# Attention keys turned by one transpose per sequence and regrouped through memory

**Trace summary.** The page is one execution under the profiler, slowest core; times in us unless marked ns, Lnnn a source line. Parts: engine busy times, 40 slices in busy tenths (PEclk is TensorE's granted clock), DMA queues, the critical chain, the costliest instruction groups (busy, mean ns, idle before and its releaser), DMA issues.

```text
span 1298.6 us, 19119 instructions
## 1 busy us (share of the span) xinstructions
PE 1222.6 (94%) x6224; PEld 627.4 (48%) x6224; DVE 818.1 (63%) x1422; ACT 628.3 (48%) x1122; POOL 294.8 (23%) x405
## 2 busy tenths in 40 slices
PE   3777999999999999999999999999999999999998
PEld 1443545545454454545445454544545455454543
DVE  4574666666666766666666666667666666665532
ACT  1444455454545545354454545545454554545332
POOL 3232213131221313131131212213122231311100
PEclk9787999999999999999999999999999999999999
DMA  8875624326252442525334252433525343251000
GB/s 221 175 164 74 154 83 139 114 83 172 64 154 83 127 126 74 173 65 154 90 110 143 68 163 73 147 106 98 149 71 150 88 131 114 95 150 42 1 33 33
DMA packets 91329, 144.66 MB, mean 111 GB/s; under 512 B 12768, under 2 KB 24032, under 8 KB 91232
## 3 DMA queue, kind: packets, MB, share of 16 engines
q1 hardware_dynamic: 87968, 140.30, 36.2%
q0 software_dynamic: 3264, 3.15, 3.0%
HBM read 85.20 MB, written 50.33 MB: 104 GB/s over the span
## 4 chain that ended last, share of the span: by engine, by line
PE 42%; issue 35%; POOL 12%; DVE 7%; DMA 2%; SPq 1%; ACT 1%; DVEq 0%; POOLq 0%; ACTq 0%
PE bank L642 11%; PE bank L684 11%; PE bank L676 9%; POOL x_t L325 6%; POOL attn_lo L317 4%; DVE act_raw L892 2%; PE bank L700 2%; PE bank L548 2%; PE bank L582 2%; PE bank L533 2%; DVE x_t L869 1%; POOL rstd L304 1%; DMA lo_scratch<-xT_lo 1%; DMA kbd<-kT 1%; DVE negmax L842 1%
## 5 line engine op out<-in xcount | busy, mean ns | idle before, releaser
L842 DVE TENSOR_REDUCE negmax<-bank 128x4 f32<-128x512 f32 x256 | 175.4, 690 | 223.7 <-PE bank L582 223.4
L438 ACT ACTIVATE gate<-bank 128x512 bf16<-128x512 f32 x256 | 152.2, 595 | 278.9 <-PE bank L676 278.9
L684 PE MATMUL bank<-xqT,wg 128*128 128x512 bf16 x1024 | 263.0, 379 | 2.8 <-DVE act_raw L892 2.7
L676 PE MATMUL bank<-xqT,wg 128*128 128x512 bf16 x1024 | 264.1, 380 | 0.0
L700 PE MATMUL bank<-wl,act_raw 128*128 128x512 fp8e4 x1024 | 250.1, 380 | 0.0
L404 ACT ACTIVATE probs<-bank 128x512 f32<-128x512 f32 x256 | 144.8, 592 | 163.1 <-PE bank L605 102.5
L892 DVE TENSOR_TENSOR act_raw<-bank,gate 128x512 fp8e4<-128x512 f32 x256 | 175.0, 684 | 48.3 <-PE bank L684 39.8
L317 POOL TENSOR_TENSOR attn_lo<-attn,attn_hi 128x512 fp32r<-128x512 f32 x64 | 81.8, 1279 | 478.7 <-ACT attn_hi L418 478.7
L684 PEld LDWEIGHTS bank<-xqT,wg 128*128 128x128 fp8e4 x1024 | 97.7, 98 | 128.9 <-DVE act_raw L892 14.6
L582 PE MATMUL bank<-kbd,xT_hi 128*128 128x512 f32 x256 | 139.5, 545 | 18.3 <-DMA kbd<-kT 9.8
L700 PEld LDWEIGHTS bank<-wl,act_raw 128*128 128x128 fp8e4 x1024 | 89.7, 98 | 117.4 <-issue 28.0
(11 more groups left out here) (60 smaller groups left out, 1419.0 us busy)
## 6 DMA issues: line engine op xcount, KB each, us to landing
qT<-hi_scratch SPq DMA_DIRECT2D x128, 256.0 KB, 3.7
x_t<-in_x SPq DMA_DIRECT2D x64, 256.0 KB, 2.8
hi_scratch<-xT_hi SPq DMA_DIRECT2D x64, 256.0 KB, 2.0
lo_scratch<-xT_lo SPq DMA_DIRECT2D x64, 256.0 KB, 2.2
qT<-lo_scratch SPq DMA_DIRECT2D x64, 256.0 KB, 3.3
kbd<-kT SPq DMA_DIRECT2D x256, 64.0 KB, 2.6
out<-out_t SPq DMA_DIRECT2D x64, 256.0 KB, 2.1
ctx_t<-in_ctx SPq DMA_DIRECT2D x16, 256.0 KB, 3.1
```

Of the source, the lines that this page charges most:

```text
L438: nc.scalar.activation(gate[t % 2][:], g_bank[t % 2][:], ACT.Gelu_apprx_tanh).then_inc(gelu_done, 1)
L676: mm = nc.tensor.matmul(g_bank[m % 2][:], wg8[:, 0, c, m * P:(m + 1) * P], xqT[q % 2][:, c, :], start=(c == 0), stop=(c == KC - 1))
L684: mm = nc.tensor.matmul(f_bank[m % 2][:], wg8[:, 1, c, m * P:(m + 1) * P], xqT[q % 2][:, c, :], start=(c == 0), stop=(c == KC - 1))
L842: nc.vector.tensor_reduce(negmax[s % 2][:].rearrange("p (j g) -> p g j", j=J)[:, g, :], b[:].rearrange("p (j t) -> p j t", j=J), AX.X, ALU ...
```

**Old kernel.**

| what | before |
|---|---|
| median of 3 runs | 1300.64 us (1298.39 to 1301.96) |
| profiled execution, its own time | 1300.2 us |
| profiled execution, span of the trace | 1298.6 us |
| TensorE busy (matmul) | 1222.6 us, 94% |
| VectorE busy | 818.1 us, 63% |
| ScalarE busy | 628.3 us, 48% |
| GpSimd busy | 294.8 us, 23% |
| q1, the hardware DMA queue | 87968 packets, 140.30 MB, 36.2% of 16 engines |
| spread `kbd<-kT` | 256 transfers of 64 KB, median 2.6 us to landing |

**Task.**

```python
qh = q.reshape(b, s, 4, 4, 32).transpose(0, 2, 3, 1, 4)   # q = layernorm(x)
kh = k.reshape(b, s, 4, 32).transpose(0, 2, 1, 3)         # k = v = ctx_512
scores = einsum('bghsd,bgtd->bghst', qh, kh) * 32 ** -0.5
out = einsum('bghst,bgtd->bghsd', softmax(scores), vh)
x = x + out.transpose(0, 3, 1, 2, 4).reshape(b, s, 512) @ Wc.T + bc
h = layernorm(x).astype(e4m3)
act = gelu(h @ w_gating[0]) * (h @ w_gating[1])           # 512 -> 2048, e4m3 inputs
x = x + act.astype(e4m3) @ w_linear                       # 2048 -> 512
```

**Change tried.** The context tile is turned whole by one transpose of 128 by 128 into a bank. ScalarE rounds it to `key_hi`, VectorE takes the remainder `key_lo`, both with (group, feature) in the 128 partitions. SyncE stores both to two scratch tensors in memory, and reads them back with the groups side by side: four reads into the blocks of `kbd`, two of the rounded part and one of the remainder into the 96 rows of `kT`.

```diff
             def keys_turned(s):                      # TensorE
-                pe.wait_ge(kslo_done, s + 1)
+                if s % R == 0:
+                    pe.wait_ge(ctx_ld[s // R % 2], 16 * (s // R // 2 + 1))
                 if s >= 1:
-                    pe.wait_ge(kT_done, s)
+                    pe.wait_ge(klo_done, s)
...
-                for g in range(G):
-                    mm = nc.tensor.transpose(k_bank_of(s)[0:KR, g * S:(g + 1) * S],
-                                             ks[s % 2][:, g].rearrange("p a d -> p (a d)"), ident_f[:])
-                mm.then_inc(kt_done, 1)
+                nc.tensor.transpose(k_bank_of(s)[:, 0:S], ctx_t[s // R % 2][:, s % R, :], ident_f[:]).then_inc(kt_done, 1)

             def keys_hi(s):                          # ScalarE
...
-                nc.scalar.activation(ks[s % 2][:, :, 0:2, :].bitcast(F32R),
-                                     ctx_t[s // R % 2][:, s % R, :].rearrange("p (g d) -> p g d", g=G).unsqueeze(2)
-                                     .broadcast_to([P, G, 2, HD]), ACT.Copy).then_inc(kshi_done, 1)
-
-            def keys_turned(s):
-                act.wait_ge(kt_done, s + 1)
-                if s >= R:
-                    act.wait_ge(sc_done, G * (s - R) + G)
-                nc.scalar.activation(kT[s % R][0:KR, :], k_bank_of(s)[0:KR, :], ACT.Copy).then_inc(kT_done, 1)
+                act.wait_ge(kt_done, s + 1)
...
+                nc.scalar.activation(key_hi[s % 2][:], k_bank_of(s)[:, 0:S], ACT.Copy).then_inc(khi_done, 1)

             def keys_lo(s):                          # VectorE
-                dve.wait_ge(kshi_done, s + 1)
-                nc.vector.tensor_tensor(ks[s % 2][:, :, 2, :],
-                                        ctx_t[s // R % 2][:, s % R, :].rearrange("p (g d) -> p g d", g=G),
-                                        ks[s % 2][:, :, 0, :], ALU.subtract).then_inc(kslo_done, 1)
+                dve.wait_ge(khi_done, s + 1)
...
+                nc.vector.tensor_tensor(key_lo[s % 2][:], k_bank_of(s)[:, 0:S], key_hi[s % 2][:].bitcast(F32),
+                                        ALU.subtract).then_inc(klo_done, 1)

+            def keys_hi(s):                          # SyncE
+                sp.wait_ge(khi_done, s + 1)
...
+                sp.dma_start(khi_scratch[s % R], key_hi[s % 2][:].bitcast(F32)).then_inc(khi_out[s % 2], 16)
+
+            def keys_lo(s):
+                sp.wait_ge(klo_done, s + 1)
...
+                sp.dma_start(klo_scratch[s % R], key_lo[s % 2][:].bitcast(F32)).then_inc(klo_out[s % 2], 16)
+
             def keys_spread(s):
-                sp.wait_ge(kT_done, s + 1)
+                sp.wait_ge(khi_out[s % 2], 16 * (s // 2 + 1))
                 if s >= 2:
                     sp.wait_ge(mx_done, G * (s - 2) + G)
                 for j in range(J):
-                    sp.dma_start(kbd[s % 2][j * HD:(j + 1) * HD, j].rearrange("d g t -> d (g t)").bitcast(F32),
-                                 kT[s % R][0:HD, :].bitcast(F32)).then_inc(kbd_in[s % 2], 16)
+                    sp.dma_start(kbd[s % 2][j * HD:(j + 1) * HD, j].bitcast(F32),
+                                 khi_scratch[s % R].rearrange("(g d) t -> d g t", g=G)).then_inc(kbd_in[s % 2], 16)
+
+            def keys_back(s):
+                sp.wait_ge(khi_out[s % 2], 16 * (s // 2 + 1))
+                for r in (0, 1):
+                    sp.dma_start(kT[s % R][r * HD:(r + 1) * HD].rearrange("d (g t) -> d g t", g=G).bitcast(F32),
+                                 khi_scratch[s % R].rearrange("(g d) t -> d g t", g=G)).then_inc(kT_in[s % R], 16)
+                sp.wait_ge(klo_out[s % 2], 16 * (s // 2 + 1))
+                sp.dma_start(kT[s % R][2 * HD:KR].rearrange("d (g t) -> d g t", g=G).bitcast(F32),
+                             klo_scratch[s % R].rearrange("(g d) t -> d g t", g=G)).then_inc(kT_in[s % R], 16)
...
                 if filled(j):                        # SyncE, prologue
                     queries_hi(j)
+                    keys_hi(j)
                     queries_lo(j)
+                    keys_lo(j)
...
                     keys_spread(j)
+                    keys_back(j)
...
                         if m in (3, 6, 9, 12):       # SyncE, periods
                             queries_lo(a + m // 3 - 1)
                             queries_hi_back(a + m // 3 - 1)
+                            keys_hi(a + m // 3 - 1)
+                            keys_lo(a + m // 3 - 1)
                         if m in (5, 8, 11):
                             queries_lo_back(a + m // 3 - 1)
-                        if m in (3, 6, 12):
-                            keys_spread(a + {3: 0, 6: 1, 12: 2}[m])
+                        if m in (4, 7, 12):
+                            keys_spread(a + {4: 0, 7: 1, 12: 2}[m])
+                        if m in (5, 8, 11):
+                            keys_back(a + m // 3 - 1)
                         if m == 13:
                             queries_lo_back(a + 3)
                             maxima(a)
+                            keys_back(a + 3)
                     keys_spread(a + 3)
                     maxima(a + 1)
...
                     if quad(n + 2):                  # VectorE, periods
+                        if m in (3, 6, 9, 12):
+                            keys_lo(a + m // 3 - 1)
                         if m in (0, 3, 6, 9):
                             normed(a + m // 3)
-                        if m in (1, 4, 7, 10):
-                            keys_lo(a + m // 3)
```

More of the change, by code:

```diff
@@ L39, in build @@
     lo_scratch = nc.dram_tensor("lo_scratch", [R, P, D], F32, kind="Internal").ap()
+    khi_scratch = nc.dram_tensor("khi_scratch", [R, P, S], F32, kind="Internal").ap()
+    klo_scratch = nc.dram_tensor("klo_scratch", [R, P, S], F32, kind="Internal").ap()
     es = ExitStack()
@@ L69, in build @@
         xT_lo = sb("xT_lo", [P, D], F32R)
-        ks = [sb(f"ks{i}", [P, G, 3, HD], F32) for i in range(2)]
+        key_hi = [sb(f"key_hi{i}", [P, S], F32R) for i in range(2)]
+        key_lo = [sb(f"key_lo{i}", [P, S], F32R) for i in range(2)]
         kT = [sb(f"kT{i}", [P, G * S], F32R) for i in range(R)]
@@ L133, in build @@
         qlo_out = sem("qlo_out")
-        kshi_done, kslo_done, kt_done, kT_done = map(sem, ("kshi_done", "kslo_done", "kt_done", "kT_done"))
+        kt_done, khi_done, klo_done = map(sem, ("kt_done", "khi_done", "klo_done"))
+        khi_out = [sem(f"khi_out{i}") for i in range(2)]
+        klo_out = [sem(f"klo_out{i}") for i in range(2)]
+        kT_in = [sem(f"kT_in{i}") for i in range(R)]
         kbd_in = [sem(f"kbd_in{i}") for i in range(2)]
@@ L205, in queries_lo_back @@
                              lo_scratch[s % R].rearrange("(j d) c -> d j c", j=J)).then_inc(qlo_in[s % R], 16)
+            def keys_hi(s):
+                sp.wait_ge(khi_done, s + 1)
+                if s >= R:
+                    sp.wait_ge(sc_done, G * (s - R) + G)
+                sp.dma_start(khi_scratch[s % R], key_hi[s % 2][:].bitcast(F32)).then_inc(khi_out[s % 2], 16)
+            def keys_lo(s):
+                sp.wait_ge(klo_done, s + 1)
+                if s >= R:
+                    sp.wait_ge(sc_done, G * (s - R) + G)
+                sp.dma_start(klo_scratch[s % R], key_lo[s % 2][:].bitcast(F32)).then_inc(klo_out[s % 2], 16)
             def keys_spread(s):
-                sp.wait_ge(kT_done, s + 1)
+                sp.wait_ge(khi_out[s % 2], 16 * (s // 2 + 1))
                 if s >= 2:
@@ L382, in keys_hi @@
             def keys_hi(s):
-                if s % R == 0:
-                    act.wait_ge(ctx_ld[s // R % 2], 16 * (s // R // 2 + 1))
+                act.wait_ge(kt_done, s + 1)
                 if s >= 2:
-                    act.wait_ge(kt_done, s - 1)
-                nc.scalar.activation(ks[s % 2][:, :, 0:2, :].bitcast(F32R),
-                                     ctx_t[s // R % 2][:, s % R, :].rearrange("p (g d) -> p g d", g=G).unsqueeze(2)
-                                     .broadcast_to([P, G, 2, HD]), ACT.Copy).then_inc(kshi_done, 1)
-            def keys_turned(s):
-                act.wait_ge(kt_done, s + 1)
-                if s >= R:
-                    act.wait_ge(sc_done, G * (s - R) + G)
-                nc.scalar.activation(kT[s % R][0:KR, :], k_bank_of(s)[0:KR, :], ACT.Copy).then_inc(kT_done, 1)
+                    act.wait_ge(khi_out[s % 2], 16 * (s // 2))
+                nc.scalar.activation(key_hi[s % 2][:], k_bank_of(s)[:, 0:S], ACT.Copy).then_inc(khi_done, 1)
             def exp(s, g):
@@ L444, in ffn_out @@
                 nc.scalar.activation(y16[s % 2][:], d_bank[s % 2][:], ACT.Copy).then_inc(y_done, 1)
-            keys_hi(0)
             for j in range(STEPS):
@@ L449, in _ @@
                     queries_hi(j)
-                if filled(j + 1):
-                    keys_hi(j + 1)
                 if first_quad(j - 6):
                     turned(j - 6)
+                if filled(j):
+                    keys_hi(j)
```

(28 more changed lines are left out.)

**Predicted.** The prediction took TensorE to bound the kernel after the first 125 us. From 1300.6 us it took 18 for transposes and added 5 for period ends and 4 for the start: 1291.6, stated as 1291 us, range 1277 to 1304.

**After the run.** New time over old: 1.0024, so close to no change.

The changed kernel takes 1303.84 us (median of 8 runs, 1301.33 to 1305.28), the kernel before 1300.43 us beside it (8 runs). The ratio is 1.0024 with a 95% interval of 1.0014 to 1.0035: a little slower. The profiled execution took 1303.39 us, with a span of 1301.2 us.

A forecast was written before the change was run, and what follows sets the result against it.

The forecast's parts named there:

- TensorE bounds the kernel after 125 us, and three of four transposes a sequence leave its queue.: After the first 125 us: TensorE busy 501.81 of 515.00 us, so work leaving its queue shortens the time.
- 56 times 0.32 us, 18 us.: TensorE's key turning after 125 us: three quarters of 0.43 us saved for 56 of 64 sequences, 18 us fewer.
- ScalarE and VectorE also lose work, but they aren't the bound there.: After the first 125 us: lighter work on these two engines was given no term in the sum.
- 0.4 us to each of 14 periods, 5 us, for late block diagonals and maxima in SyncE's queue.: Near each period's end: maxima queued behind two stores, fourth sequence's spread waiting for a buffer; estimated 5 us more.
- Five transfers more take 3.0 us of SyncE's queue per sequence, of about 15 us.: SyncE's queue, each sequence: five more transfers at 591 ns issue each, 3.0 us against about 15 us, mostly hidden.
- The memory trip costs 4 us in the first 125 us.: First 125 us: with DMA engines already busy, the memory trip and more, smaller packets lengthen block-diagonal waits, 4 us more.
- The strongest way to the other side: Late block diagonal or maxima stop TensorE, 21 us over 14 periods, plus 10 us at start: 1314 us; slower overall 0.16.

**Why the prediction was wrong.**

The forecast was 1291 us; 1303.84 lies just inside the stated range, at its slow end, but the kernel became slower, not faster.

The main cause of the measured outcome is a wait that the change put into TensorE's queue: 14 times 1.18 us, 16.6 us, for the keys' PSUM bank. The turning of the feed-forward's inputs uses the same bank as the keys. Before, it waited for ScalarE's copy of the keys; after, for VectorE's `keys_lo`, which at step 12 stands behind the residual and its statistics (550.82 to 552.44 us in the trace after), though its input was there at 549.66. With `keys_lo` moved ahead of the residual at that one step, and nothing else, the kernel took 1286.29 us, 0.9892 of before (0.9863 to 0.9920), where the changed kernel took 1.0024. With the wait for the residual alone added to the old kernel, that took 1312.57 us, 1.0104 of before. Of the 17 us between 1.0024 and 0.9892, an estimated 3.9 us were held in the old kernel already, by ScalarE's copy (14 times 0.28 us). So the account is about 13 us more for the new wait, 12.4 us less for the transposes and an estimated 2 us more for the rest, some 3 us in all, as measured.

- "TensorE bounds the kernel after 125 us, and three of four transposes a sequence leave its queue." Right. With the three put back and all else as changed, the kernel took 1.0124 of before against 1.0024, 13 us more; put back with `keys_lo` moved ahead too, 12.4 us more (1298.69 against 1286.29).
- "56 times 0.32 us, 18 us." Too large, since not all four sites of a period (the keys are turned at steps 2, 5, 8 and 11) were bound by TensorE's queue. At step 3 its projection waits for VectorE's residual in any case, so the 0.32 us saved at step 2 came back as idle time (the waits for `x_t` went from 4.6 to 7.8 us). About 0.9 us of 1.29 a period were to be had.
- "ScalarE and VectorE also lose work, but they aren't the bound there." This is the step that failed: the sum has no term for a wait of TensorE for VectorE, it put that wait at nothing. It measured 1.18 us in each of 14 periods, 16.6 us. The engines' busy shares say nothing on when a bank comes free. VectorE's total fell by 13.5 us, but a short task of 0.27 us, moved to a late place in its queue, became the last thing that TensorE waited for. The release that changed hands, from ScalarE's copy to VectorE's subtraction, stood in the diff and was not followed through VectorE's queue.
- "0.4 us to each of 14 periods, 5 us, for late block diagonals and maxima in SyncE's queue." The loss per period was sought in the wrong queue. The row of maxima did come later, but in the trace after, TensorE waits for it in two of 14 periods only, 0.9 us in all. With four transposes again and `keys_lo` moved ahead, so that the memory trip stays, the kernel took 0.9988 of before (0.9972 to 1.0004); with the 3.9 us that the old kernel lost to ScalarE's copy, that leaves an estimated 2 us for the trip and all else, where 9 us were charged (5 here and 4 at the start).
- "Five transfers more take 3.0 us of SyncE's queue per sequence, of about 15 us." Both figures were off and neither mattered: a sequence lasts 19.1 us (76.44 us a period, four sequences), and the issue of a block-diagonal transfer became shorter, not longer (below).
- "The memory trip costs 4 us in the first 125 us." Not shown as such. The longest wait for the block diagonal was 8.3 us before and 12.9 after, but in the three other kernels with the same memory trip it was 9.6, 8.0 and 7.9, so the growth is not the trip's alone. At the end of the prologue the gelu table load comes at 131.80 us against 130.92 before; with the trip it came at 131.29 to 131.80 in four traces, and without it at 130.92 and, in the old kernel with the wait for the residual added, at 129.12. That is 0.4 to 2.7 us later with the trip, by one trace of each kernel; the two without it differ by 1.8 us themselves.

To the last point, the waits of TensorE for the block diagonal in the whole trace after (sum, times, longest); the sum over three times was 9.8 us before:

```profile
PE bank L601 <- DMA kbd<-khi_scratch: 15.7, 3, 12.9
```

The strongest way to the other side was named as 1.5 us a period in TensorE. Its size was near (1.18 us), its reason was not: the bank, not the block diagonal or the maxima.

The Trainium skill, Perfetto Trace Analysis, section "Identifying the Most-Contended Engine", says that matmul busy share is not a good measure of how close TensorE is to its limit, and to judge by weight-load busy share and by the share of peak arithmetic. No run here shows how close TensorE is to its limit. What this case adds is that neither busy time forecast the change of the total: matmul busy fell by 22.9 us and weight-load busy by 21.0 us, while the time rose by 3.4 us.

**What to carry to other kernels.**

When a change moves the last reader of a shared PSUM buffer to another engine, follow the release and not the work: find in that engine's queue what stands ahead of the new reader, and compare its end with the time at which the next writer comes to the bank. Before a saving is multiplied by its count, look at each site in the timeline: where the engine waits for another one just behind it, the saving there is idle time. A wait that appears once per period with no releaser named is found by setting the timelines of all readers of its buffer side by side.

**What the runs showed of the hardware.**

The spread of the keys became faster in both of its times, though it reads from memory in four times as many pieces. Issuing it took SyncE's queue a median of 427 ns, against 591 ns before, and from issue to landing it took 2.0 us against 2.6 us; the three other kernels with the memory trip had 428 to 432 ns and 2.0 us, the old kernel with a wait added 591 ns and 2.6 us. The line of the tile `kbd` after (min/median/max ns of the issue):

```profile
L230 SPq DMA_DIRECT2D kbd<-khi_scratch x256: 302/427/1353, 13.7 to 1172.9; - x128
```

The queue moved 158624 packets in place of 87968, 1.8 times as many, and its share of the 16 engines rose only from 36.2% to 42.0%. Not every transfer became faster: the first row of maxima of a period took a median of 3.1 us from issue to landing over 14 periods, against 2.0 before. Whether the shorter times of the spread come from the source, memory in place of SBUF, from the shape of the rows or from the step at which they are issued was not tried.
